# fp32 attention scores in four row strips of TensorE, in place of stacked bf16 parts

## What was changed

q and k stay in fp32 and in SBUF. `take_qk` writes each of them twice with a 0/1 scale per partition, once for even and once for odd heads, so that each head has a strip of 32 rows: 16 with data, 16 that are zero but for one. That one row holds 1 in k and, after `add_max`, the negated maximum in q. The bf16 split, the passage through DRAM and the stacks are gone. A `quad` of TensorE is two transposed and two natural score matmuls, each on its own strip and its own PSUM bank, with contraction over 32 rows instead of 99 or 96, in fp32 instead of bf16. VectorE reduces two natural heads with one instruction (128 x 1024), the maxima are transposed in fp32 (8 transposes of 128 x 128 in a batch in place of 32 with 3 columns), and `add_max` adds them to q in one instruction per group. GpSimd masks the first pair and VectorE the second, where it was the other way round. `exp_pair` waits for the plain gather and for the masking of the pair, and no longer for the masked gather. Half of the gathers of masked probabilities move between the two quads of a unit; projections of q, k, v and transposes of masks take other places.

```diff
-            def load_stacks(n, p):
-                after(parts_ready, n + 1)
-                after(stack_loaded, n * 2 * len(PARTS) * 16)
-                sp.dma_start(part_dram, qk_part[:]).then_inc(parts_out, 16)
-                after(parts_out, (n + 1) * 16)
-                if not (isinstance(n, int) and n < 2):
-                    after(st_done, (n - 1) * UNITS * 2)
-                for s, (pq, pk) in enumerate(PARTS):
-                    for stack, part, t in ((q_stack[p], pq, 0), (k_stack[p], pk, 1)):
-                        sp.dma_start(stack[s * DH:(s + 1) * DH, :, :],
-                                     part_dram[:, part, t, :].rearrange("(h d) n -> d h n", d=DH)).then_inc(stack_loaded, 16)
-
...
-            def split_qk(n):
-
-                pool.wait_ge(qk_ready, (n + 1) * 4)
-                nc.gpsimd.tensor_tensor(qk_rest[:], qk[:], qk_part[:, 0], ALU.subtract).then_inc(rest_ready, 1)
-
-            def split_rest(n):
-
-                pool.wait_ge(part1_ready, n + 1)
-                nc.gpsimd.tensor_tensor(qk_part[:, 2], qk_rest[:], qk_part[:, 1], ALU.subtract).then_inc(parts_ready, 1)
...
             def mask_pair(b, p, u, first):
 
                 if not (first and u < 2):
                     pool.wait_ge(gathered, b * UNITS + u - 1)
-                pool.wait_ge(exp_done, (b * UNITS + u + 1) * 2)
+                pool.wait_ge(exp_done, (b * UNITS + u) * 2 + 1)
                 pool.wait_ge(mask_ready, (b + 1) * NMASK)
                 nc.gpsimd.tensor_tensor(
-                    masked[:, u % 2, 2:4, :], probs[:, u % 2, 2:4, :],
+                    masked[:, u % 2, 0:2, :], probs[:, u % 2, 0:2, :],
                     maskT[p][:, 0, u % CH, :].rearrange("p (a n) -> p a n", a=1).broadcast_to([P, 2, N]),
                     ALU.mult).then_inc(pool_mask_done, 1)
...
-            def take_qk(n, t):
+            def take_qk(n, p, t):
+
                 act.wait_ge(qk_done, n * 2 + t + 1)
-                act.wait_ge(parts_ready, n)
-                act.wait_ge(parts_out, n * 16)
-                for out in (qk[:, t, :], qk_part[:, 0, t, :]):
-                    nc.scalar.activation(out, misc[:], ACT.Identity, bias=(bq_col, bk_col)[t][:, 0:1]).then_inc(qk_ready, 1)
...
-
-            def take_rest(n):
-                act.wait_ge(rest_ready, n + 1)
-                nc.scalar.activation(qk_part[:, 1], qk_rest[:], ACT.Copy).then_inc(part1_ready, 1)
-
-            def take_mask(n, p, k, first=False):
+                out, bias = ((qs[p], bq_sel), (ks[p], bk_sel))[t]
+                for g in range(HG):
+                    nc.scalar.activation(out[:, g, :], misc[:], ACT.Identity, scale=sel[:, g:g + 1],
...
             def exp_pair(b, u, pair, first=False):
                 act.wait_ge(st_done, (b * UNITS + u) * 2 + pair + 1)
-                if pair == 0 and not (first and u < 2):
-                    act.wait_ge(gathered, (b * UNITS + u - 1) * R)
+                if not (first and u < 2):
+                    if general:
+                        act.wait_ge(gathered, (b * UNITS + u - 1) * R)
+                    else:
+                        act.wait_ge(prob_gathered, b * UNITS + u - 1)
+                        act.wait_ge((pool_mask_done, mask_done)[pair], b * UNITS + u - 1)
                 nc.scalar.activation(probs[:, u % 2, 2 * pair:2 * pair + 2, :], st_ps[:, 2 * pair:2 * pair + 2, :],
                                      ACT.Exp, scale=SCALE).then_inc(exp_done, 1)
 
...
-            def take_nat(n, g, k):
-
-                for j in range(2):
-                    c = 2 * (k % 2) + j
-                    dve.wait_ge(nat_done, 2 * (nat_count(n, g) + k) + j + 1)
-                    nc.vector.tensor_reduce(row_max[:, g, k // 2, c:c + 1], nat_ps[:, j, :], AX_X, ALU.max).then_inc(nat_used, 1)
-
...
-            def split_max(n, g):
-
-                m = row_max[:, g].rearrange("p h c -> p c h")
...
-                dve.wait_ge(max_turned, n * HG + g)
-                nc.vector.tensor_scalar(max_part[:, :, :, 0], m, -1.0, None, ALU.mult).then_inc(max_step, 1)
-                dve.wait_ge(max_step, i + 1)
-                nc.vector.scalar_tensor_tensor(out=max_rest[:], in0=m, scalar=-1.0, in1=max_part[:, :, :, 0],
-                                               op0=ALU.mult, op1=ALU.subtract).then_inc(max_step, 1)
-                dve.wait_ge(max_step, i + 2)
-                nc.vector.tensor_copy(max_part[:, :, :, 1], max_rest[:]).then_inc(max_step, 1)
-                dve.wait_ge(max_step, i + 3)
-                nc.vector.tensor_tensor(max_part[:, :, :, 2], max_rest[:], max_part[:, :, :, 1],
-                                        ALU.subtract).then_inc(max_parts, 1)
-
...
+            def take_natural(n, g, c, s):
+
+                dve.wait_ge(nat_done, lot(n, g, c, s) + 1)
+                h = (HPG // 2) * (1 - s)
+                nc.vector.tensor_reduce(neg_max[:, g, c, h:h + 2, DH * (1 - g)], nat_ps[:], AX_X, ALU.max,
+                                        negate=True).then_inc(nat_used, 1)
+
+            def add_max(n, p, g):
 
                 dve.wait_ge(max_turned, n * HG + g + 1)
-                nc.vector.tensor_copy(q_stack[p][KROWS:STACK, g * HPG + 2:(g + 1) * HPG, :],
-                                      max_ps[:, 2:4, :]).then_inc(max2_ready, 1)
+                nc.vector.tensor_tensor(qs[p][:, g, :], qs[p][:, g, :], max_ps, ALU.add).then_inc(max_ready, 1)
 
...
-                            take_nat(n, g, nats[0])
-                        if u > 0:
-                            read_b(b, p, u - 1, first, last)
-                        mask_unit(b, p, u, 0, 0, first)
-                        if early:
-                            take_nat(n, g, nats[1])
-                        maxima(u)
-                        if not early:
-                            for k in nats:
...
+                        n, _, g, c = nat
+                        take_natural(n, g, c, 0)
+                    if not general:
+                        mask_unit(b, p, u, 1, 0, first)
...
+                        take_natural(n, g, c, 1)
+                    for r in range(R if general else 0):
+                        for pair in range(2):
...
             def turn_max(n, g):
-                pe.wait_ge(max_parts, n * HG + g + 1)
-                for h in range(HPG):
-                    for c in range(CH):
-                        last = nc.tensor.transpose(max_ps[:, h, c * P:(c + 1) * P], max_part[:, c, h, :], ident_b[:])
+                pe.wait_ge(nat_used, n * LOTS + (g + 1) * GLOTS)
+                for c in range(CH):
+                    last = nc.tensor.transpose(max_ps[:, c * P:(c + 1) * P],
+                                               neg_max[:, g, c].rearrange("p i w -> p (i w)"), ident_f[:])
                 last.then_inc(max_turned, 1)
...
-            def natural(n, p, g, k):
-
-                if k == 0:
-                    pe.wait_ge(max_ready, n * HG + g)
-                    pe.wait_ge(max2_ready, n * HG + g)
-                h = g * HPG + k // 2
+            def natural_waits(n, g, c, s):
+
+                if c == 0 and s == 0:
+                    if g == 0:
+                        pe.wait_ge(qk_ready, 4 * (n + 1))
+                    if not (isinstance(n, int) and n == g == 0):
+                        pe.wait_ge(max_ready, n * HG + g)
+                if not (isinstance(n, int) and n == g == c == s == 0):
+                    pe.wait_ge(nat_used, lot(n, g, c, s))
+
+            def natural(p, g, c, s):
+
                 for j in range(2):
-                    c = 2 * (k % 2) + j
-                    if not (isinstance(n, int) and n == g == k == 0):
-                        pe.wait_ge(nat_used, 2 * (nat_count(n, g) + k) + j - 1)
-                    nc.tensor.matmul(nat_ps[:, j, :], q_stack[p][0:KROWS, h, c * P:(c + 1) * P],
-                                            k_stack[p][0:KROWS, h, :], start=True, stop=True).then_inc(nat_done, 1)
...
-            def scores(b, p, u, first=False):
+                    i = (HPG // 2) * (1 - s) + j
+                    last = nc.tensor.matmul(nat_ps[:, j, :], qs[p][ROWS[i], g, c * P:(c + 1) * P], ks[p][ROWS[i], g, :],
+                                            start=True, stop=True)
+                last.then_inc(nat_done, 1)
+
+            def score_waits(b, u, pair, first=False):
+
+                if u % CH == 0:
+                    pe.wait_ge(max_ready, b * HG + u // CH + 1)
+                if not (first and u == 0):
+                    pe.wait_ge(exp_done, (b * UNITS + u - 1) * 2 + pair + 1)
+
+            def scores(p, u, pair):
 
                 g, jc = u // CH, u % CH
-                for pair in range(2):
-                    if jc == 0:
-                        pe.wait_ge((max_ready, max2_ready)[pair], b * HG + g + 1)
-                    if not (first and u == 0):
-                        pe.wait_ge(exp_done, (b * UNITS + u - 1) * 2 + pair + 1)
-                    for i in range(2):
```

(245 more changed lines are left out.)

252 lines of the change are left out of this document (86 added, 166 removed).

## The program it belongs to

```python
q = (src @ Wq + bq).reshape(Bb, Nn, h, dh).transpose(0, 2, 1, 3)
k = (src @ Wk + bk).reshape(Bb, Nn, h, dh).transpose(0, 2, 1, 3)
scores = jnp.einsum('bhid,bhjd->bhij', q, k) / np.sqrt(dh)
attn = jax.nn.softmax(scores, axis=-1)
out = jnp.zeros_like(q)
for r in range(Wv.shape[0]):
    v_r = (src @ Wv[r] + bv[r]).reshape(Bb, Nn, h, dh).transpose(0, 2, 1, 3)
    mask = (adj_matrix == r)[:, None]
    out = out + jnp.einsum('bhij,bhjd->bhid', attn * mask, v_r)
attn_out = out.transpose(0, 2, 1, 3).reshape(Bb, Nn, Dm) @ Wo + bo
...
```

## Baseline

| | us |
|---|---|
| median of three runs (lowest to highest) | 1346.38 (1343.1 to 1350.6) |
| the profiled execution: time / span | 1354.29 / 1352.5 |
| busy in the span: TensorE / VectorE / ScalarE / GpSimd | 1191.9 / 983.0 / 758.1 / 696.7 |
| attention: one batch (start of one load of `adj_in` at 413.19 to that of the next at 459.19) | 46.0 |
| attention: start of the first matmul of `gather` | 69.02 |

### One profiled run, no edit

One profiled execution on the slowest core, in us unless ns is written; L12 is line 12 of the kernel. 1 busy time (PEld: TensorE's weight loads), 2 busy tenths in 40 slices (PEclk: granted clock), 3 DMA queues, 4 the chain that ended last, 5 costly groups with the idle time before them and its releaser, 6 DMA issues. The chain is left out here.

```text
span 1352.5 us, 23502 instructions
## 1 busy us (share of the span) xinstructions
PE 1191.9 (88%) x7244; PEld 600.9 (44%) x7244; DVE 983.0 (73%) x2170; ACT 758.1 (56%) x1129; POOL 696.7 (52%) x464
## 2 busy tenths in 40 slices
PE   5599999999999999999999856999659999999995
PEld 2123233333323332333233314777536677677674
DVE  2588888888988888888888824555247777878762
ACT  2356675666666666656675524555246657557551
POOL 4257666676676676667766335555102233333342
PEclk9999999999999999999999977999879999999998
DMA  4815536534752555265435013222132232222210
GB/s 108 147 40 101 97 89 112 85 93 86 132 86 83 96 103 96 88 109 91 99 76 85 17 35 95 93 79 71 52 114 96 81 94 86 92 93 75 81 47 24
DMA packets 88186, 115.82 MB, mean 86 GB/s; under 512 B 9664, under 2 KB 61248, under 8 KB 88128
## 3 DMA queue, kind: packets, MB, share of 16 engines
q1 hardware_dynamic: 88128, 115.12, 38.0%
HBM read 81.54 MB, written 33.55 MB: 85 GB/s over the span
## 5 line engine op out<-in xcount | busy, mean ns | idle before, releaser
L295 POOL TENSOR_TENSOR masked_f<-probs_f,maskT_f 128x1024 f32<-128x1024 f32 x128 | 309.2, 2420 | 221.9 <-ACT probs_f L389 190.9
L484 DVE TENSOR_REDUCE row_max_f<-nat_ps_f 128x1 f32<-128x512 f32 x512 | 325.5, 681 | 70.5 <-PE nat_ps_f L675 68.8
L389 ACT ACTIVATE probs_f<-st_ps_f 128x1024 f32<-128x1024 f32 x256 | 251.3, 1023 | 91.4 <-PE st_ps_f L688 90.2
L515 DVE TENSOR_TENSOR masked_f<-probs_f,maskT_f 128x1024 f32<-128x1024 f32 x128 | 232.8, 1819 | 5.6 <-issue 3.3
L675 PE MATMUL nat_ps_f<-k_stack_f,q_stack_f 96*128 96x512 bf16 x512 | 174.1, 399 | 56.0 <-DVE row_max_f L484 34.7
L675 PEld LDWEIGHTS nat_ps_f<-k_stack_f,q_stack_f 96*128 96x128 bf16 x512 | 40.1, 98 | 243.6 <-DVE row_max_f L484 171.9
L705 PE MATMUL out_ps_f<-masked_f,v_stat_f 128*32 128x512 f32 x1024 | 142.9, 608 | 2.1 <-POOL masked_f L295 2.0
L705 PE MATMUL out_ps_f<-probs_f,v_stat_f 128*32 128x512 f32 x1024 | 139.6, 618 | 0.5
L688 PE MATMUL st_ps_f<-q_stack_f,k_stack_f 99*128 99x512 bf16 x512 | 134.4, 381 | 0.4
L277 POOL TENSOR_SCALAR adj_is_f<-adj_in_f 128x512 bf16<-128x512 int32 x64 | 124.2, 1942 | 4.9 <-DMA adj_in_f<-in_adj 4.9
L1598 DVE SCALAR_TENSOR_TENSOR g_tm<-g_a_ps,g_col,g_a 128x512 f32<-128x512 f32 x128 | 86.9, 742 | 25.4 <-ACT g_col L1424 17.2
(11 more groups left out here) (140 smaller groups left out, 1940.1 us busy)
## 6 DMA issues: line engine op xcount, KB each, us to landing
adj_in_f<-in_adj SPq DMA_DIRECT2D x16, 1024.0 KB, 5.6
g_neg<-neg SPq DMA_DIRECT2D x32, 512.0 KB, 3.4
part<-qk_part_f SPq DMA_DIRECT2D x16, 768.0 KB, 3.3
q_stack_f<-part SPq DMA_DIRECT2D x96, 128.0 KB, 6.4
k_stack_f<-part SPq DMA_DIRECT2D x96, 128.0 KB, 7.1
neg<-neg_out_f SPq DMA_DIRECT2D x16, 512.0 KB, 10.8
x_in_f<-in_x SPq DMA_DIRECT2D x16, 256.0 KB, 2.9
attn<-attn_sb_f SPq DMA_DIRECT2D x16, 256.0 KB, 2.1
```

What stands on the lines that cost most here:

```text
L295: nc.gpsimd.tensor_tensor(masked[:, u % 2, 2:4, :], probs[:, u % 2, 2:4, :], maskT[p][:, 0, u % CH, :].rearrange("p (a n) -> p a n", a=1). ...
L389: nc.scalar.activation(probs[:, u % 2, 2 * pair:2 * pair + 2, :], st_ps[:, 2 * pair:2 * pair + 2, :], ACT.Exp, scale=SCALE).then_inc(exp_d ...
L484: nc.vector.tensor_reduce(row_max[:, g, k // 2, c:c + 1], nat_ps[:, j, :], AX_X, ALU.max).then_inc(nat_used, 1)
L515: nc.vector.tensor_tensor(masked[:, slot, 2 * pair:2 * pair + 2, :], probs[:, u % 2, 2 * pair:2 * pair + 2, :], maskT[p][:, r, u % CH, :]. ...
```

## Timing with the edit

New time over old: 1.0272, so slower.

The kernel takes 1382.68 us after the change (median of four runs, 1380.86 to 1383.21) against 1344.77 us before (four runs, 1343.1 to 1350.6). The ratio is 1.0272, 95% interval 1.0237 to 1.0306: slower, where 1304 us was predicted. The profiled execution of after spans 1381.2 us, 28.7 more than that of before.

What follows compares the result with a forecast made beforehand. The prediction took TensorE as the tightest engine in attention, VectorE next, each also waiting for the other. From 1346 us it took 27 for the start and 15 for the batches, giving 1304 us, range 1255 to 1368.

Steps and rivals of the forecast that it cites:

- the start: Before the first gather: without the DRAM passage the first natural scores start near 15 us, so 27 us come off.
- TensorE's own work: Attention batches: scores from 18.6 to 17.8 us, transposes of maxima perhaps 1 us less; 1 us a batch net, 15 in all.
- TensorE's score work: Each attention batch: 32 natural and 32 score matmuls, together 18.6 us, become 16 quads of 17.8 us.
- the transposes of the maxima: TensorE in each attention batch: the changed transposes save perhaps 1 us.
- The fp32 group of four: TensorE's quad in attention: 1.11 us each, 17.8 us a batch, if row strips run side by side like column strips.
- The loop: Attention, TensorE and VectorE: quad, reduction, mask, reduction take 5.3 us a unit, 42.4 a batch, giving most of the gain back.
- unhidden weight loads: Row strips' weight loads in attention make a quad 1.5 us, not 1.1; 102 us more, about 1400; slower given 0.21.

## Afterwards

### Why the prediction was wrong

**Main cause.** The change reduces two natural scores with one instruction and frees their two PSUM banks together, so that these matmuls and their reduction can't overlap; and since scores and naturals now start as one group of four, TensorE's scores wait for VectorE's reduction too. The joint reduction put alone into the old kernel made that 2.25% slower (1383.46 us): the first gather came 8.4 us later, and TensorE waited 1.1 us more a batch. In the changed kernel, with the reductions cut to half their columns (half of the maxima left out, TensorE's work the same), the time was 1303.28 us (one run), about 80 less, and TensorE was busy for 86.43 of 86.73 us. The two terms that were to pay for this, the start and TensorE's own work, gave nothing. In place of the forecast gain the kernel lost 38 us.

**The start was said to give 27 us; it gave 0.7.** This is the largest failed step. That the first natural scores would start near 15 us was right (16.75 instead of 41.99); that everything behind would move with them was wrong. From there to the first gather the old kernel took 27.0 us and the new one 51.6. Of the 24.6 us more, 16 are the eight lots of natural scores (two heads each), at 3.4 us each (matmuls 2.08, reduction 1.23, strictly in turn) where the old pairs came every 1.39 us. Another 13 are work that had run under the wait for the stacks of q and k from DRAM and now stands in the chain: 6 between the lots, mostly the projections of v, and 7 between the first scores and the first gather, where mask transposes, a projection of the next batch and ScalarE's conversions now lie. The shorter way of the maxima, without the bf16 split, gives 4.3 back. In this stretch the matmuls also take nearly twice their later time, 2.08 us against 1.13 for the same projection: that fits the 1.2 GHz level and not 2.4, although the profile's column of the granted clock reads 1.00, and TensorE had been waiting for one engine or another between its matmuls. The first gather started at 68.33 instead of 69.02. With half reductions it started at 64.6, 3.7 us earlier, near the 8 x 0.5 that such a chain would give.

**TensorE's score work was said to fall by 0.8 us a batch and the transposes of the maxima by 1; TensorE's own time rose by 1.1.** The fp32 group of four was sized well (17.8 us a batch forecast, 17.2 measured). The old work was mis-sized: 18.6 us was a sum of busy times, which count each isolated pair's way through the array. From start to next start, waits taken out, the old matmuls took 16.4 us (7.6 scores, 8.8 naturals). The transposes gave 0.5 us back and not 1, and gathers, projections and the other transposes took 0.8 more in their new places. In sum TensorE's own time in a batch went from 42.7 to 43.8 us, nearly all of the 1.2 us by which a batch of the middle grew instead of shrinking by 1. Its waits stayed at 3.4 us: 1.3 us of waits for the bf16 parts of the maxima went, and the wait for the joint reduction took their place.

**The loop was seen, but taken to be short enough.** The prediction counted 42.4 us a batch for quad, reduction, mask and reduction, below the 46.0 of the batch, and so had it only eat up a gain. But two streams that are each nearly as long as the batch didn't hide in one another, each in its strict order: with half reductions TensorE needs 43.4 us a batch, with whole ones 47.2.

**The last batches weren't foreseen.** There the intervals grow to 48.8, 50.9 and 51.8 us, 15.3 of the 28.7 us between the two profiles, and TensorE's waits for the reduction from 3.3 to 5.3, 7.1 and 10.3. VectorE's mask grows from 1.45 us in the middle to 1.95 in the mean, as it collides with GpSimd's multiplication; 0.5 x 8 = 4 us accounts for the 3.7 by which 50.9 exceeds 47.2. The old kernel's mask grew as well, from 1.8 to 2.07, and its interval stayed at 46.1, with banks that came free one by one; that this is the reason is likely, but not shown. With GpSimd's multiplication cut to 32 columns the last intervals were 46.2, 46.6 and 45.9 and the time 1355.07 us, 0.37% above the old kernel; with the mask pairs swapped back alone, 47.1, 47.6 and 46.9 and 1371.72 us, 1.61% above. What sets the phase of the two multiplications in the last batches wasn't tried.

**The way to slower that was named, unhidden weight loads, did not occur.** (By its own terms, 1346 - 27 + 102, it came to 1421 us and not to about 1400.) A group of four takes 1.07 us from its start to the next instruction's, and with nothing to wait for TensorE is busy without a gap. The time of the strips still counts in full: with one bf16 pass in place of two fp32 ones the kernel took 1241.75 us. That slower came true by 38 us was no merit of this rival.

**Undoing the pairing alone is no remedy.** With the two banks released one by one in the changed kernel, TensorE's visible waits vanished, but matmuls that started apart shared the array less: their stream grew from 17.2 to 20.3 us a batch, and the time was 1375.3 us, still 1.96% above the old kernel instead of 2.72%. In this kernel the strips wanted both banks free at the same moment, and the one pair of banks wasn't while it was being reduced. A second pair wasn't tried.

### What to carry to other kernels

Joining two reductions into one saves little (here 2 x 0.68 against 1.23 us) and costs the overlap of producer and consumer if they own just that pair of banks; count the loop with nothing overlapped, for the start with durations read there, before the removed work. Size TensorE's work from start to next start, not from busy sums. Work removed ahead of a chain moves only the chain's first instruction: ask what each link costs behind it, and what other work the removed wait had hidden.

### What the runs showed of the hardware

- Four fp32 matmuls of 32 rows and 512 columns on four row strips and four banks take 1.07 us together from their start to the next instruction's, and one fp32 matmul on all 128 rows 1.06 by the same measure. In bf16 four strips take 0.33 us where nothing waits, and four of 99 rows in turn 7.6 / 8 = 0.95, 2.9 times as long. The Trainium skill, "TensorE: Matmul & The Clock Gate", section "Measured speedup vs the span model", has a measured speedup of 3.07 for four row tiles of 32 rows and 512 columns. This case's 2.9 is near it, and in fp32 part of the gain went when the members started apart (20.3 us a batch instead of 17.2).
- A VectorE multiplication of two SBUF tiles takes 1.22 us alone and 3.17 when GpSimd's of 2.13 us starts 0.04 us ahead of it: the excess of 1.95 us is nearly the whole of GpSimd's instruction. The Trainium skill, "SBUF — State Buffer", section "Who interferes with whom", says that a VectorE instruction with two inputs in SBUF contends with a GpSimd instruction that reads SBUF, that the contention is an exclusive lock in which issue order decides who blocks, and that on trn2 a `tensor_reduce` never contends. These lines agree, and the reduction stays at 1.22 us in the mean in the last batches too.
- The granted clock read 1.00 between 16 and 68 us, while a projection of k took 2.07 us there (at 62.89 us) and 1.12 in the middle (at 445.80). Here the duration of the same matmul told the level, and that column didn't.
